# Expert results added to the residual in DRAM by the scatter DMA

**Profile.** The page is one execution under the profiler, slowest core; times in us unless marked ns, Lnnn a source line. Parts: engine busy times, 40 slices in busy tenths (PEclk is TensorE's granted clock), DMA queues, the critical chain, the costliest instruction groups (busy, mean ns, idle before and its releaser), DMA issues.

```text
span 592.2 us, 12819 instructions
## 1 busy us (share of the span) xinstructions
PE 483.3 (82%) x3854; PEld 373.3 (63%) x3855; DVE 331.5 (56%) x912; ACT 294.1 (50%) x455; POOL 243.6 (41%) x323
## 2 busy tenths in 40 slices
PE   4689999999999963699999990699734999999930
PEld 2434545454555452699999990456534999899930
DVE  5676777777777358344444444525775444444422
ACT  3442555555555823466666650444314666666600
POOL 4451221212121205377777753000035577677622
PEclk9775999999999975699999995689755999999985
DMA  4544333333331201111121114000011112111234
GB/s 117 142 133 122 103 80 106 102 100 93 98 113 55 73 2 75 25 46 51 46 50 50 46 38 151 0 1 0 2 75 24 34 46 50 42 50 50 47 92 138
DMA packets 28099, 39.48 MB, mean 67 GB/s; under 512 B 7032, under 2 KB 18872, under 8 KB 27816
## 3 DMA queue, kind: packets, MB, share of 16 engines
q1 hardware_dynamic: 22704, 28.40, 16.3%
q0 software_dynamic: 5248, 10.75, 7.3%
q10 hardware_dynamic: 120, 0.00, 0.0%
HBM read 27.20 MB, written 11.53 MB: 65 GB/s over the span
## 4 chain that ended last, share of the span: by engine, by line
PE 65%; DVE 13%; issue 6%; DMA 5%; POOL 5%; ACT 4%; ACTq 0%; SPq 0%; POOLq 0%; DVEq 0%
PE PS L416 10%; PE PS L424 10%; PE PS L432 10%; PE PS L1155 7%; PE PS L1194 6%; PE PS L1178 6%; PE PS L1184 2%; DVE XW L198 2%; PE PS L1159 2%; DMA G<-xn_dram,gidx 2%; PE PS L663 2%; POOL y_dram L575 2%; DMA SCR<-y_dram 2%; DVE cmax L1328 2%; PE PS L407 1%
## 5 line engine op out<-in xcount | busy, mean ns | idle before, releaser
L1328 DVE TENSOR_REDUCE cmax<-PS 128x1 f32<-128x384 f32 (+3 forms) x176 | 110.7, 641 | 39.5 <-PE PS L1159 36.1
L1073 ACT ACTIVATE SCR<-PS 128x1024 f32<-128x1024 f32 (+1 forms) x96 | 81.6, 880 | 75.7 <-PE PS L1184 75.1
L524 DVE TENSOR_TENSOR hs<-hs,PS 128x512 f32<-128x512 f32 x78 | 53.6, 688 | 91.5 <-PE PS L424 91.5
L486 ACT ACTIVATE wcur<-WE 128x1024 f32 x78 | 82.6, 1058 | 44.2 <-PE PS L424 34.1
L575 POOL DMA_INDIRECT y_dram<-ytile,sidx x78 | 79.9, 1024 | 56.5 <-PE PS L407 32.8
L568 POOL DMA_INDIRECT G<-xn_dram,gidx x78 | 80.3, 1029 | 28.5 <-issue 23.2
L416 PE MATMUL PS<-xt,wcur 128*128 128x128 f32 x624 | 85.8, 282 | 0.0
L424 PE MATMUL PS<-xt,wcur 128*128 128x128 f32 x624 | 84.3, 279 | 0.0
L432 PE MATMUL PS<-WE,hs 128*128 x624 | 82.6, 275 | 1.3 <-DVE ytile L540 1.3
L416 PEld LDWEIGHTS PS<-xt,wcur 128*128 128x128 f32 x624 | 79.3, 199 | 0.0
L424 PEld LDWEIGHTS PS<-xt,wcur 128*128 128x128 f32 x624 | 78.2, 197 | 0.0
(11 more groups left out here) (171 smaller groups left out, 613.0 us busy)
## 6 DMA issues: line engine op xcount, KB each, us to landing
QA<-q_dram SPq DMA_DIRECT2D x16, 288.0 KB
KA<-k_dram SPq DMA_DIRECT2D x48, 96.0 KB
SCR<-y_dram SPq DMA_DIRECT2D x16, 256.0 KB, 5.0
xn_dram<-XW SPq DMA_DIRECT2D x2, 1088.0 KB, 4.0
WE<-wg SPq DMA_DIRECT2D x8, 256.0 KB, 2.7
WE<-wu SPq DMA_DIRECT2D x8, 256.0 KB, 2.8
WE<-wd SPq DMA_DIRECT2D x8, 256.0 KB, 2.9
k_dram<-WE SPq DMA_DIRECT2D x12, 128.0 KB
```

Source lines behind the costliest of these rows:

```text
L486: nc.scalar.activation(wcur[par][:, :], WGU[:, ds(off, 2 * HID)], ACT.Copy).then_inc(s["w"], 1)
L1073: nc.scalar.activation(PT[par][:, a0:a0 + na, SEG[kb]:SEG[kb] + n], src, ACT.Exp).then_inc(exp_done, 1)
L1328: nc.vector.reduce_max(cmax[hg % 2][:, a0:a0 + na, i], PS[:, (NM * hg + k) % 2, 0:na * n].rearrange("p (a n) -> p a n", a=na), AX.X).then_ ...
```

**Timings so far.**

| | us |
|---|---|
| time, median of 3 runs | 593.45 |
| profiled execution: own time | 593.99 |
| profiled execution: span of the trace | 592.2 |
| TensorE (PE) busy | 483.3 (82%) |
| GpSimd (POOL) busy | 243.6 (41%) |
| scatters, line 575, 78 of them: busy on GpSimd | 79.9, mean 1024 ns each |
| gathers, line 568, 78 of them: busy on GpSimd | 80.3, mean 1029 ns each |
| loads of `y_dram` into SCR, issue to landing, median | 5.0 |

**Task.**

```python
x = x + attn_a(layernorm(x))          # softmax attention, 16 heads
x = x + ffn(layernorm(x))             # expert layer, f = 0
x = x + attn_b(layernorm(x))          # linear attention
x = x + ffn(layernorm(x))             # expert layer, f = 1

def ffn(x, Wr, Wg, Wu, Wd):           # 8 experts, hidden 512
    top_vals, top_idx = top_k(x @ Wr, 2)
    combine = sum(softmax(top_vals)[..., None] * one_hot(top_idx, 8), axis=1)
    h = silu(einsum('nc,ech->neh', x, Wg)) * einsum('nc,ech->neh', x, Wu)
    eo = einsum('neh,ehc->nec', h, Wd) * DEPTH_SCALE
    return einsum('ne,nec->nc', combine, eo)
```

**Patch.** The residual X is stored to a DRAM array `acc_dram` ahead of the scatters, and each scatter adds its rows to it (`compute_op=ALU.add`). Both choices of a token now have the same row, so each scatter waits until the one before it has landed. Afterwards X is loaded back from there (f = 0), or the output is copied from there, DRAM to DRAM, in two halves from two queues (f = 1). The loads of both halves and the sums on VectorE and GpSimd (`sum_outputs`, `pair_sums`) go.

```diff
-        y_dram = [dram(f"y_dram{f}", ((2 * T + 2) * P, D)) for f in range(2)]
+        acc_dram = [dram(f"acc_dram{f}", ((2 * T + 2) * P, D)) for f in range(2)]
...
             def scatter(n):
                 pool.wait_ge(s["y"], n + 2)
-                nc.gpsimd.indirect_dma_start(y_dram[f], bass.IndirectOffsetOnAxis(sidx[:, n:n + 1], axis=0),
+                if n:
+                    pool.wait_ge(scat[(n - 1) % 2], 16 * ((n - 1) // 2 + 1))
+                nc.gpsimd.indirect_dma_start(acc_dram[f], bass.IndirectOffsetOnAxis(sidx[:, n:n + 1], axis=0),
                                              ytile[n % 2][:, :], None, bounds_check=(2 * T + 2) * P - 1,
-                                             oob_is_err=True).then_inc(scat[n % 2], 16)
+                                             oob_is_err=True, compute_op=ALU.add).then_inc(scat[n % 2], 16)
...
             pool.wait_ge(s["idx"], f + 1)
+            pool.wait_ge(s["acc_set"], 32)
...
             sp.dma_start(xn_dram[f].rearrange("(p t) d -> p t d", p=P), XW[:, :, :]).then_inc(s["xn_stored"], 16)
+            rows = "(p t) d -> p t d" if f == 0 else "(t p) d -> p t d"
+            sp.dma_start(acc_dram[f][0:T * P, :].rearrange(rows, p=P), X[:, :, :]).then_inc(s["acc_set"], 16)
+            sp.dma_start(acc_dram[f][2 * T * P:(2 * T + 2) * P, :].rearrange("(p t) d -> p t d", p=P),
+                         X[:, 0:2, :]).then_inc(s["acc_set"], 16)
             for i in range(2):
                 sp.wait_ge(s[f"scat{i}"], 16 * ((N_SLOT_TILES + 1 - i) // 2))
-            for g in range(B):
-                for choice, Y in enumerate((Y0, Y1)):
-                    y = y_dram[f][T * P * choice:T * P * (choice + 1), :].rearrange("(p t) d -> p t d", p=P)
-                    sp.dma_start(Y[:, BT * g:BT * g + BT, :], y[:, BT * g:BT * g + BT, :]).then_inc(s[f"y_loaded{g}"], 16)
+            if f == 0:
+                for g in range(B):
+                    gs = slice(BT * g, BT * g + BT)
+                    sp.dma_start(X[:, gs, :], acc_dram[0][0:T * P, :].rearrange("(p t) d -> p t d", p=P)[:, gs, :]
+                                 ).then_inc(s[f"x_loaded{g}"], 16)
...
-            for g in range(B):
-                sp.wait_ge(FS[1]["out_sum"], g + 2)
-                sp.dma_start(out[g].rearrange("(t p) d -> p t d", p=P), X[:, BT * g:BT * g + BT, :]).then_inc(out_stored, 16)
-            sp.wait_ge(out_stored, 16 * B)
+            half = T * P // 2
+            sp.dma_start(out.rearrange("b s d -> (b s) d")[0:half, :].rearrange("(k r) d -> k (r d)", k=16),
+                         acc_dram[1][0:half, :].rearrange("(k r) d -> k (r d)", k=16)).then_inc(out_stored, 16)
+            sp.wait_ge(out_stored, 32)
...
             for g in range(B):
-                sum_outputs(dve, 0, g)
+                dve.wait_ge(FS[0][f"x_loaded{g}"], 16)
                 ln_stats(dve, link, 2, g)
```

More of the change, by code:

```diff
@@ L95, in build @@
         up_to = CON[:, 682:746].rearrange("p (e k) -> p e k", e=E)
-        pcol2 = CON[:, 746:747]
         padrow = CON[:, 747:747 + N_SLOT_TILES]
@@ L249, in build @@
         ytile = [sb(f"ytile{i}", [P, D]) for i in range(2)]
-        Y0 = SCR[:, 0:4096].bitcast(f32).rearrange("p (t d) -> p t d", d=D)
-        Y1 = SCR[:, 4096:8192].bitcast(f32).rearrange("p (t d) -> p t d", d=D)
         def ffn_sems(f):
             names = ("onehots oh_tile oh_place xn_stored gath0 gath1 gath2 gath3 xT xt w gate up silu "
-                     "h down wsel y scat0 scat1 y_loaded0 y_loaded1 y_loaded2 y_loaded3 out_sum pair_sum")
+                     "h down wsel y scat0 scat1 acc_set x_loaded0 x_loaded1 x_loaded2 x_loaded3")
             return {**{n: sem(f"f{f}_{n}") for n in names.split()}, **ROUTE_SEMS}
@@ L329, in route_vector @@
                                                 ALU.mult, ALU.add))
-            nc.vector.tensor_scalar(gidx[:, :], row_i[:, :], T * P - 1, None, ALU.bitwise_and).then_inc(s["gidx"], 1)
+            nc.vector.tensor_copy(gidx[:, :], row_i[:, :]).then_inc(s["gidx"], 1)
             link(nc.vector.tensor_scalar(tok[:, 0, :], occ_tok[:, 0, :], -1.0, 1.0, ALU.mult, ALU.add))
             link(nc.vector.tensor_tensor(tok[:, 1, :], tok[:, 0, :], padrow, ALU.mult))
+            if f:
+                link(nc.vector.scalar_tensor_tensor(row_i[:, :], occ_tok[:, 1, :], float(P), occ_tok[:, 2, :],
+                                                    ALU.mult, ALU.add))
             nc.vector.tensor_tensor(sidx[:, :], tok[:, 1, :], row_i[:, :], ALU.add).then_inc(s["idx"], 1)
@@ L467, in ffn_scalar_route @@
                 nc.scalar.activation(RHS[:, cs, 2, :], RHS[:, cs, 0, :], ACT.Copy,
-                                     scale=pcol if c < NCH // 2 else pcol2).then_inc(s["oh_place"], 1)
+                                     scale=pcol).then_inc(s["oh_place"], 1)
         def load_table(function):
@@ L1003, in _ @@
                 ffn_pool(pool, f)
-                pair_sums(pool, f)
         @block.scalar
@@ L1114, in _ @@
             ffn_scalar(act, 1)
+            for i in range(2):
+                act.wait_ge(FS[1][f"scat{i}"], 16 * ((N_SLOT_TILES + 1 - i) // 2))
+            half = T * P // 2
+            act.dma_start(out.rearrange("b s d -> (b s) d")[half:2 * half, :].rearrange("(k r) d -> k (r d)", k=16),
+                          acc_dram[1][half:2 * half, :].rearrange("(k r) d -> k (r d)", k=16)).then_inc(out_stored, 16)
         @block.tensor
@@ L1393, in _ @@
             ffn_vector(dve, 1)
-            for g in range(B):
-                sum_outputs(dve, 1, g)
 def kernel(**inputs):
```

**Effect.** The kernel now needs 15.4% more time.

The changed kernel takes 685.02 us (median of 4 runs, 682.15 to 688.92) against 593.31 us for the kernel before in the same session: a ratio of 1.1539, 95% interval 1.146 to 1.1617. The profiled execution took 682.15 us, its span is 680.3 us.

A forecast was written before the change was run, and what follows sets the result against it. The prediction took TensorE to bound the expert loops before, and a chain of scatter landings and GpSimd restarts after. It summed 593.45 + 65 (loops) - 14 (tails) = 645 us, 8 times in 10 between 608 and 690.

The forecast's parts named there:

- TensorE is the bound before, and nobody waits for a scatter's landing: Expert loops before the change: TensorE busy 103.64 of 109.00 us, one slot tile every 2.77 us; landings awaited only at the end.
- overlap freely: Expert loops before the change: GpSimd's scatters were said to overlap freely, with nobody waiting for their landing except at the end.
- Even with a landing as fast as before, a chained tile takes about 2.96 us, which costs 14 us: Expert loops: landing 2.25 us plus 0.71 us restart exceeds today's 2.77 us; 76 waits cost 76 x 0.19 = 14 us.
- The 0.71 us taken for the restart: Chained scatters: 0.71 us between the release of GpSimd and the start of its next instruction.
- The added read makes the landing 0.65 us longer, so that a tile takes 3.6 us and the loops grow by 65 us: Expert loops: the adding scatter's DRAM read, estimated at 0.65 us, makes a tile 3.6 us; loops grow 76 x 0.86 = 65 us.
- anything up to 1.6 us: Adding scatter: possible extra read time, from a gather landing after 2.61 us, some 1.03 us of it GpSimd's own work.
- The tails save 14 us: 9 at the end, 5 between the layers: After the loops: a plain 1 MB copy ends about 9 us sooner; one load and no sums between layers save some 5 us.
- The store of X hides behind the routing: Before the scatters: storing X to DRAM should hide behind the routing; no cost was put in the sum.
- Rival: the landing stays as it is, the restart overlaps, 580 us: Expert loops: landing near 2.25 us, 0.71 us overlaps, TensorE stays the bound, only tails count: 580 us; faster by over 1%: 0.08.

**Why the prediction came out as it did.**

The direction and the main mechanism were right, a chain of landings and restarts; several of its sizes were not: 645 us forecast, 685.0 us measured. The main cause of the slowdown is that the scatters became a chain. Each waits until the one before has landed, 3.30 us, and starts 0.86 us after that, so a tile of 128 rows takes 4.2 us where TensorE needs 2.8 us. With the wait taken out and the addition kept, the kernel took 604.6 us instead of 685.0 (the kernel before took 596.3 us in the session of the first figure, 593.3 us in that of the second).

- *TensorE is the bound before, and nobody waits for a scatter's landing.* Right. With plain scatters, no wait and only the new tails the loops were as long as before (211.8 us for both) and the kernel took 574.7 us. That the scatters "overlap freely" was not so, though: one landed 2.25 us after its start, and the next started 2.77 us after it. What overlapped was a landing and GpSimd's work on the next gather.
- *Even with a landing as fast as before, a chained tile takes about 2.96 us, which costs 14 us.* The sign was right, the size not: with the wait kept and a plain scatter the tiles were 3.17 us apart in the median and the wait cost 39.5 us. The 0.71 us taken for the restart was one piece of the chain; with the short pieces beside it, it is 0.83 to 0.86 us, which gives 3.09 us a tile. The rest of the 3.17 us is a path that the forecast had no place for: a gather stands between two scatters, and GpSimd's scatter, gather and restart, 1.02 + 0.30 + 1.01 + 0.83 us, end a little after the landing and the restart.
- *The added read makes the landing 0.65 us longer, so that a tile takes 3.6 us and the loops grow by 65 us.* This is the term that was mis-sized most. (Its own sum is slightly off as well: 2.96 + 0.65 - 2.77 is 0.84 us a tile and 64 us, not 0.86 and 65.) The landing grew by 1.05 us, from 2.25 to 3.30 us, a tile takes 4.2 us, and the loops grew by 107.3 us. More than half of the growth lies before the transfer: GpSimd's own work on a scatter went from 1.02 to 1.59 us, which the prediction had taken as fixed, and the scatter's first packet starts 2.16 instead of 1.60 us after the instruction (medians of 78). From the first packet to the end of the last it takes 0.81 us instead of 0.34, so the transfer grew by 0.47 us. That 0.65 us is near to this is luck: the rows allowed anything up to 1.6 us. GpSimd's work also costs without any chain, 29.9 us with the wait taken out, since with it and the gather a tile fills 3.2 us of GpSimd.
- *The tails save 14 us: 9 at the end, 5 between the layers.* Right for the part between the layers (20.6 to 15.5 us), too small for the end: 20.1 us became 5.6 us. Two copies of half a megabyte, DRAM to DRAM, ran from two queues side by side and landed 4.0 and 5.2 us after their issue; the path that they replaced was a chain of loads, sums on two engines, and stores. With neither wait nor addition the kernel took 574.7 us against 596.3 us before the change, so the tails alone are worth 21.6 us (16.5 to 24.6).
- *The store of X hides behind the routing.* Right: it has landed long before the first scatter.
- *Rival: the landing stays as it is, the restart overlaps, 580 us.* It did not come about. Only with the wait and the addition both taken out did the kernel come near it, at 574.7 us, the tails being worth more than the 14 us in that sum.

The errors had opposite signs. The loops were 42 us too low (107 instead of 65): of a tile's missing 0.55 us, 0.40 are the landing and 0.15 the restart. The time after the loops was taken 5 us too long. That makes 37 of the 40 us; the other 3 are the difference between the median runs and the profiled ones.

That a wait is needed at all is stated by the Trainium skill, page "DMA: Bandwidth & Descriptors", section "Rules for kernel authors": an accumulating DMA reads its destination and writes it later, nothing holds the bytes in between, and the earlier DMA's semaphore has to be waited for. No run here put two unguarded additions on the same rows, so no run shows a lost one.

**What to carry to other kernels.**

When transfers whose landings nobody waited for become dependent on each other, what counts is no longer the engine's share per transfer but its whole latency plus the restart of the engine that waits; compare that sum with the period of the loop, and remember that a loop with other work on the issuing engine has little slack for either. That each landing comes before the next transfer starts, as here before the change (2.25 against 2.77 us), does not make the wait free: the restart comes on top. An operation moved into a DMA need not be free for the engine that issues it, here 0.56 us a scatter: look at the busy time of the issue itself, too. And judge the halves of a change separately: here the new tails, worth 21.6 us, were hidden under loops that lost 107 us.

**What the runs showed of the hardware.**

An indirect scatter of 128 rows with addition occupies GpSimd for 1.59 us instead of 1.02 us and moves the same bytes, by the profile's count, in many more packets. The line of GpSimd's DMA queue reads so, first with additions (the changed kernel), then with neither addition nor wait; columns are packets, MB, and share of 16 engines' span.

```profile
q0 software_dynamic: 13984, 10.75, 12.7%
```

```profile
q0 software_dynamic: 5248, 10.75, 7.4%
```

Spread over the 78 scatters that is 112 packets more for each ((13984 - 5248) / 78). By the packets' sizes in the traces a plain scatter moves its 128 rows as 16 packets of 4096 bytes, eight rows in each, and an adding one as 128 packets of 512 bytes, one for each row. The longer landing divides so: 0.56 us more until the first packet starts, as much as GpSimd's work is longer, and 0.47 us more from there to the end of the last packet.

The Trainium skill, page "Collectives: The Full Stack", section "The bandwidth ceiling: the fold count and why AG ≠ RS ≠ AR", says of a ReduceScatter that its addition in the DMA path needs two source reads, with one descriptor for each, where a copy has one. No run here shows the second read: the profile counts 25.11 MB read from HBM with the addition and without it. How the 0.47 us divide between reading the destination and handling more packets was not measured.
